# A two-layer attention and expert kernel: the first two weight quarters of each expert stage are loaded a stage earlier

**Profiler page.** The page is one execution under the profiler, slowest core; times in us unless marked ns, Lnnn a source line. Parts: engine busy times, 40 slices in busy tenths (PEclk is TensorE's granted clock), DMA queues, the critical chain, the costliest instruction groups (busy, mean ns, idle before and its releaser), DMA issues. The chain is left out here.

```text
span 3983.6 us, 58721 instructions
## 1 busy us (share of the span) xinstructions
PE 3664.3 (92%) x22074; PEld 3381.2 (85%) x22074; DVE 2503.3 (63%) x4820; ACT 2022.0 (51%) x4025; POOL 226.5 (6%) x183
## 2 busy tenths in 40 slices
PE   7999999999999999883799999689999999998757
PEld 7899999989999999863799999679999999998546
DVE  5477777666666666646444444357777777777545
ACT  4455555555555555511354454346666666665234
POOL 0100000000000000020012112000000000000214
PEclk9999999999999999996899999899999999999769
DMA  6644444444443444232445444342323232321346
GB/s 202 201 142 142 143 141 141 142 141 122 120 116 112 111 113 114 59 106 75 145 125 137 129 135 134 97 158 69 101 70 101 68 101 77 93 72 35 94 146 160
DMA packets 275600, 467.03 MB, mean 117 GB/s; under 512 B 49104, under 2 KB 185424, under 8 KB 263032
## 3 DMA queue, kind: packets, MB, share of 16 engines
q1 hardware_dynamic: 262264, 443.43, 36.7%
q0 software_dynamic: 13056, 19.86, 2.8%
HBM read 290.35 MB, written 101.76 MB: 98 GB/s over the span
## 5 line engine op out<-in xcount | busy, mean ns | idle before, releaser
L68 PE MATMUL a_up<-c_hi,weights 128*128 128x362 f32 (+1 forms) x3072 | 858.6, 334 | 0.1
L874 ACT ACTIVATE a_probs<-a_sc,a_neg_max 100x722 f32<-100x722 f32 x501 | 433.1, 865 | 681.8 <-DVE a_neg_max L958 681.6
L68 PE MATMUL a_up<-weights,c_hi 128*121 128x512 f32 x2304 | 723.5, 395 | 0.0
L68 PEld LDWEIGHTS a_up<-c_hi,weights 128*128 128x128 f32 x3072 | 555.8, 189 | 1.5 <-DVE a_k_low L932 0.9
L68 PE MATMUL a_up<-c_lo,weights 128*128 128x362 f32 (+1 forms) x1536 | 503.6, 328 | 0.0
L68 PEld LDWEIGHTS a_up<-weights,c_hi 128*121 128x121 f32 x2304 | 422.1, 183 | 90.1
L68 PE MATMUL a_up<-weights,c_lo 128*121 128x512 f32 x1152 | 475.0, 412 | 13.1 <-PEq L108 11.4
L958 DVE TENSOR_REDUCE a_neg_max<-a_sc 100x1 f32<-100x722 f32 x501 | 452.7, 904 | 46.7 <-PE a_sc L802 46.5
L858 ACT ACTIVATE a_kx<-a_up,a_bk 128x362 fp32r<-128x362 f32 (+1 forms) x768 | 387.8, 561 | 123.8 <-PE a_up L68 123.6
L810 PE MATMUL a_tp<-ident,a_probs 100*121 100x100 f32 x3072 | 411.4, 271 | 22.4 <-DVE a_probs L950 21.9
L965 DVE TENSOR_TENSOR a_pt<-a_tp,a_pt 121x600 fp32r<-121x600 f32 x512 | 397.8, 777 | 37.2 <-ACT a_pt L880 28.4
(11 more groups left out here) (273 smaller groups left out, 6176.1 us busy)
## 6 DMA issues: line engine op xcount, KB each, us to landing
f_w_raw<-in_L_w SPq DMA_DIRECT2D x80, 1024.0 KB
c_hi<-ctx_parts SPq DMA_DIRECT2D x32, 1452.0 KB, 7.0
c_lo<-ctx_parts SPq DMA_DIRECT2D x32, 1452.0 KB, 12.0
a_q_in<-queries SPq DMA_DIRECT2D x512, 50.0 KB, 2.2
c_raw<-in_ctx_t SPq DMA_DIRECT2D x16, 1452.0 KB, 6.7
ctx_parts<-c_hi SPq DMA_DIRECT2D x16, 1452.0 KB, 5.0
ctx_parts<-c_lo SPq DMA_DIRECT2D x16, 1452.0 KB, 9.0
a_kx<-a_k_low SPq DMA_DIRECT2D x256, 90.5 KB, 2.2
```

The lines of the kernel that those rows point to most:

```text
L68: last = nc.tensor.matmul(out, w, m, start=(first and n == 0), stop=(final and n == len(todo) - 1))
L874: nc.scalar.activation(probs[:, k % 2, 0:NK].rearrange("p (a n) -> p a n", a=2), scores_at(k, last)[0:NQ, :, 0:KH], ACT.Exp, bias=neg_max[ ...
```

**Starting point.**

- median of 3 runs: 3979.24 us (3973.47 to 3985.28)
- the profiled execution: 3985.73 us, span 3983.6 us
- PE busy: 3664.3 us, 92%
- DVE busy: 2503.3 us, 63%
- ACT busy: 2022.0 us, 51%
- DMA, mean over the span: 117 GB/s
- page, DMA issues: load of 50 KB of queries, median from issue to landing: 2.2 us

**Reference program.**

```python
# x: (16, 100, 512), ctx_1024: (16, 722, 512), all float32
x = x + L0_xattn(layernorm(x), ctx_1024, ctx_1024)      # 16 heads of 64
x = x + L0_ffn(layernorm(x))       # 8 experts, FF = 2048, each takes its 400 best tokens
x = x + L1_xattn(layernorm(x), ctx_1024)                # 16 heads of 32
x = x + L1_ffn(layernorm(x))       # 8 experts, FF = 512, each token goes to its best expert

def L0_ffn(x):                     # xt = x as (1600, 512)
    S = sigmoid(xt @ Wg).T
    G, I = top_k(S, 400)
    hid = gelu(einsum('ekh,ehf->ekf', xt[I], W1) + b1[:, None, :])
    out = (einsum('ekf,efh->ekh', hid, W2) + b2[:, None, :]) * G[..., None]
    return zeros_like(xt).at[I.reshape(-1)].add(out.reshape(-1, h))

def L1_ffn(x):                     # C = 1600 / 8 = 200 slots per expert
    gate, idx = max(softmax(x @ Wr + br)), argmax(...)
    combine = gate * one_hot(idx) * one_hot(position in the expert, below C)
    expert_in = einsum('nd,nec->ecd', x, combine)
    h = relu(einsum('ecd,edf->ecf', expert_in, W1) + b1)
    return einsum('ecd,nec->nd', einsum('ecf,efd->ecd', h, W2) + b2, combine)
```

**Change tried.** The raw buffers of the two weight quarters are allocated before `output_stage`. That stage loads quarter 0 (layer 0: 0 and 1) behind its first store, and `route_stage` makes the high parts of quarter 0 on ScalarE, in the SBUF space of the attention weights; layer 1's second quarter (expert 1) is loaded behind the stores of the gated rows and gates. VectorE makes the low parts of quarter 0 at the start of the expert stage. The next load there waits until expert 0's gather has landed, and each gathered tile has a semaphore of its own. Of the expert stages the diff shows `ffn_stage`; `ffn_stage_turned` is changed in the same way.

```diff
 def output_stage(...):
                     sp.dma_start(rows(acc, slice(0, D)), x_all[:]).then_inc(stored, 16)
+                    w1_raw, w2_raw, _, w_early = ahead_w
+                    for q in range(1 if gated else 2):
+                        e, part = divmod(q, w1.shape[2] // TW)
+                        cols = slice(part * TW, (part + 1) * TW)
+                        sp.dma_start(w1_raw[:, q], w1[e, :, cols].rearrange("(c p) n -> p c n", p=P)).then_inc(w_early[q], 16)
+                        sp.dma_start(w2_raw[:, q], w2[e, cols, :].rearrange("(c p) n -> p c n", p=P)).then_inc(w_early[q], 16)
...
 def route_stage(...):
                     sp.dma_start(rows(slice(D, TABLE_W)), gates[:]).then_inc(stored, 16)
+                if gated:
+                    e, part = divmod(1, w1.shape[2] // TW)
+                    cols = slice(part * TW, (part + 1) * TW)
+                    sp.dma_start(w1_raw[:, 1], w1[e, :, cols].rearrange("(c p) n -> p c n", p=P)).then_inc(w_early[1], 16)
+                    sp.dma_start(w2_raw[:, 1], w2[e, cols, :].rearrange("(c p) n -> p c n", p=P)).then_inc(w_early[1], 16)
                 sp.wait_ge(stored, 16 * (3 + 2 * (SLOT_MAX // NQ)))
...
+                act.wait_ge(w_early[0], 32)
+                for raw, high in ((w1_raw, even[0]), (w2_raw, even[2])):
+                    for c in range(DC):
+                        nc.scalar.activation(high[:, c], raw[:, 0, c], ACT.Copy)
...
 def ffn_stage(...):
-                load(0, 0)
-                load(0, 1)
                 def program(e, ep, i, last):
                     for q in range(NQD):
                         u = ep * NQD + q
+                        if e == 0 and q == 0:
+                            for s in range(NS):
+                                sp.wait_ge(gathered[0][s], 16)
                         if not last or u + 2 < 2 * NQD:
                             sp.wait_ge(w1_lo_d, (e * NQD + q + 1) * FQ)
                             sp.wait_ge(w2_lo_d, (e * NQD + q + 1) * FQ)
...
-                        ).then_inc(gathered[par], 16)
+                        ).then_inc(gathered[par][s], 16)
...
-                for c in range(FQ):
-                    w_high(0, 1, c)
                 x_high(0, 0)
...
                 def turn(e):
                     par = e % XR
-                    pe.wait_ge(gathered[par], (e // XR + 1) * (16 * NS))
                     for s in range(NS):
+                        pe.wait_ge(gathered[par][s], (e // XR + 1) * 16)
                         pe.wait_ge(x_lo, e * NS + max(s - 1, 0))
...
 def two_layers_kernel(...):
             with ExitStack() as mid:
+                even = [weights[:, i].rearrange("p (c n) -> p c n", c=DC) for i in range(4)]
+                early_w = Stage(nc, mid, f"e{n}")
+                ahead_w = (early_w.sb("w1_raw", [P, 2, DC, TW], F32), early_w.sb("w2_raw", [P, 2, DC, TW], F32), even,
+                           [early_w.sem(f"w_early{q}") for q in range(2)])
```

More of the change, by code:

```diff
@@ L1006, in _, with output_stage @@
                 batches(program)
-def output_stage(nc, tag, ident, x_rows, weights, T, bo, attended, wg, bg_cols, acc, table, logits_t, logits, gated, keep):
+def output_stage(nc, tag, ident, x_rows, weights, T, bo, attended, wg, bg_cols, acc, table, logits_t, logits, gated, keep, ahead_w, w1, w2):
     x_all, xn, zero, gate, gates, stored = keep
@@ L1236, in _, with route_stage @@
                     last.then_inc(lt_done, 1)
-def route_stage(nc, tag, ident, logits_t, logits, choose, slots, capacity, slot_rows, table, gated, keep):
+def route_stage(nc, tag, ident, logits_t, logits, choose, slots, capacity, slot_rows, table, gated, keep, ahead_w, w1, w2):
     x_all, xn, zero, gate, gates, stored = keep
+    w1_raw, w2_raw, even, w_early = ahead_w
     NS = slots // NQ
@@ L1479, in _, with ffn_stage @@
                     last.then_inc(hot_used, 1)
-def ffn_stage(nc, tag, ident, table, acc, slot_rows, w1, b1_cols, w2, b2, slots, act_func):
+def ffn_stage(nc, tag, ident, table, acc, slot_rows, w1, b1_cols, w2, b2, slots, act_func, ahead_w):
     NS = slots // NQ
@@ L1492, in ffn_stage @@
         st = Stage(nc, ctx, tag)
[L1493 to L1496, removed]
+        w1_raw, w2_raw, even, w_early = ahead_w
+        w1_hi, w1_lo = (even[0], st.sb("w1_hi", [P, DC, FQ * P], F32R)), (even[1], st.sb("w1_lo", [P, DC, FQ * P], F32R))
+        w2_hi, w2_lo = (even[2], st.sb("w2_hi", [P, FQ, D], F32R)), (even[3], st.sb("w2_lo", [P, FQ, D], F32R))
         b1 = st.sb("b1", [P, E * FT], F32)
@@ L1515, in ffn_stage @@
         rows_to_set = st.sem("rows_to_set")
-        rows_set, gathered = st.sem("rows_set"), [st.sem(f"gathered{i}") for i in range(XR)]
+        rows_set, gathered = st.sem("rows_set"), [[st.sem(f"gathered{i}_{s}") for s in range(NS)] for i in range(XR)]
         x_turned, x_hi, x_lo = st.sem("x_turned"), st.sem("x_hi"), st.sem("x_lo")
@@ L1603, in w_high @@
                 def w_high(par, uses, c):
-                    act.wait_ge(w_in[par], uses * 32)
-                    nc.scalar.activation(w1_hi[:, par, c], w1_raw[:, par, c], ACT.Copy).then_inc(w1_hi_d, 1)
-                    nc.scalar.activation(w2_hi[:, par, c], w2_raw[:, par, c], ACT.Copy).then_inc(w2_hi_d, 1)
-                for c in range(FQ):
-                    w_high(0, 1, c)
+                    if uses == 1:
+                        act.wait_ge(w_early[par], 32)
+                    else:
+                        act.wait_ge(w_in[par], (uses - 1) * 32)
+                    nc.scalar.activation(w1_hi[par][:, c], w1_raw[:, par, c], ACT.Copy).then_inc(w1_hi_d, 1)
+                    nc.scalar.activation(w2_hi[par][:, c], w2_raw[:, par, c], ACT.Copy).then_inc(w2_hi_d, 1)
                 x_high(0, 0)
@@ L1641, in w_low @@
                 def w_low(n, par, c):
-                    dve.wait_ge(w1_hi_d, n * FQ + c + 1)
-                    nc.vector.tensor_tensor(w1_lo[:, par, c], w1_raw[:, par, c], f32(w1_hi[:, par, c]),
+                    if n > 0:
+                        dve.wait_ge(w1_hi_d, (n - 1) * FQ + c + 1)
+                    nc.vector.tensor_tensor(w1_lo[par][:, c], w1_raw[:, par, c], f32(w1_hi[par][:, c]),
                                             ALU.subtract).then_inc(w1_lo_d, 1)
-                    dve.wait_ge(w2_hi_d, n * FQ + c + 1)
-                    nc.vector.tensor_tensor(w2_lo[:, par, c], w2_raw[:, par, c], f32(w2_hi[:, par, c]),
+                    if n > 0:
+                        dve.wait_ge(w2_hi_d, (n - 1) * FQ + c + 1)
+                    nc.vector.tensor_tensor(w2_lo[par][:, c], w2_raw[:, par, c], f32(w2_hi[par][:, c]),
                                             ALU.subtract).then_inc(w2_lo_d, 1)
@@ L1705, in second @@
                             rows = slice(s * NQ, (s + 1) * NQ)
-                            ops = three_passes((h_hi[:, f % 2, rows], h_lo[:, f % 2, rows]), (w2_hi[:, par, f], w2_lo[:, par, f]))
+                            ops = three_passes((h_hi[:, f % 2, rows], h_lo[:, f % 2, rows]), (w2_hi[par][:, f], w2_lo[par][:, f]))
                             for k, (w, mv) in enumerate(ops):
@@ L1720, in program @@
                             product(nc, hp[f % 2][:], [
-                                ((w1_hi[:, par, c, cols], w1_lo[:, par, c, cols]), (xe_hi[:, ep, c], xe_lo[:, ep, c]))
+                                ((w1_hi[par][:, c, cols], w1_lo[par][:, c, cols]), (xe_hi[:, ep, c], xe_lo[:, ep, c]))
                                 for c in range(DC)]).then_inc(h_done, 1)
@@ L1730, in _, with ffn_stage_turned @@
                 experts(program)
-def ffn_stage_turned(nc, tag, ident, table, acc, slot_rows, w1, b1_cols, w2, b2_cols, slots, act_func):
+def ffn_stage_turned(nc, tag, ident, table, acc, slot_rows, w1, b1_cols, w2, b2_cols, slots, act_func, ahead_w):
     NS = slots // NQ
@@ L1765, in ffn_stage_turned @@
         rows_to_set = st.sem("rows_to_set")
-        rows_set, gathered = st.sem("rows_set"), [st.sem(f"gathered{i}") for i in range(2)]
+        rows_set, gathered = st.sem("rows_set"), [[st.sem(f"gathered{i}_{s}") for s in range(NS)] for i in range(2)]
         x_turned, x_hi, x_lo = st.sem("x_turned"), st.sem("x_hi"), st.sem("x_lo")
@@ L1952, in turn @@
                 def turn(e, par, gathers):
-                    pe.wait_ge(gathered[par], gathers * (16 * NS))
                     for s in range(NS):
+                        pe.wait_ge(gathered[par][s], gathers * 16)
                         pe.wait_ge(x_lo, e * NS + max(s - 1, 0))
@@ L1979, in second @@
                             cols = slice(c * P, (c + 1) * P)
-                            ops = three_passes((w2_hi[:, par, f, cols], w2_lo[:, par, f, cols]), (h_hi[:, f % 2], h_lo[:, f % 2]))
+                            ops = three_passes((w2_hi[par][:, f, cols], w2_lo[par][:, f, cols]), (h_hi[:, f % 2], h_lo[:, f % 2]))
                             for k, (w, mv) in enumerate(ops):
@@ L2055, in two_layers_kernel @@
```

(6 more changed lines are left out.)

**Outcome.** Run time stayed within half a per cent, down by 0.35%.

In 12 runs of each, the changed kernel took 3969.87 us at the median (3963.92 to 3979.91) and the kernel before 3985.84 us (3973.47 to 3990.6). The ratio is 0.9965, with a 95% interval of 0.9955 to 0.9975: faster by 0.35%, or 13.9 us of the 3979.24 us that the prediction started from (9.9 to 17.9 us). The two medians alone differ by 16.0 us. The median of before in this larger set lies 6.6 us above the 3979.24 us of its first three runs. Of the experiments' runs, one of the kernel with one wait for all tiles took 12503 us, with a granted clock of 0.279 (0.955 to 0.96 in its other runs); its ratio leaves that run out, its median of ten counts it.

What follows compares the result with a forecast made beforehand. TensorE was taken to bound most of the span, except where it waits at the start of the two expert stages. The terms 9 + 7 = 16 us, taken from 3979.2, gave 3963 us, range 3953 to 3973.

Steps and rivals of the forecast that it cites:

- the two idle stretches of TensorE: Start of each expert stage: TensorE waits for the first gather and first weights' split; only these gaps shrink, 16 us together.
- counter-case: Both layers: the gather needs its 8 us even alone; only the weight split leaves the path, about 4 us each, giving 3971 us.
- The landing of a gather tile: Layer 0's expert stage: estimated 3 us from last issue to landing, a little above the 2.2 us of a 50 KB load.
- Layer 0's term: Start of layer 0's expert stage: first product near 1918.6 instead of 1927.64, a gain of 9 us.
- Layer 1's term: Start of layer 1's expert stage: first product at 3857 instead of 3864.26, a gain of 7 us.
- the 2 us added: Layer 1: product at 3857, not 3855, because the second quarter's 2 MB probably still move during the gather.
- What was charged nothing: Earlier stages: early loads lie where transfers have room, ScalarE's extra copies follow its own work; no cost charged.
- the split of the weights, made ahead: Expert stages: splitting the first weights ahead leaves the path; about 4 us in each layer if only that leaves.
- The rest of the span: Everything behind the two gaps should shift as it is, with no gain or loss of its own.

**Why the prediction was right, and where its terms were off.**

The prediction put the whole gain into the two idle stretches of TensorE ahead of the expert stages, 9 us in layer 0 and 7 us in layer 1, and gave 3963 us with 3953 to 3973. Measured were 3969.87 us and a ratio of 0.9965 (0.9955 to 0.9975), a gain of 13.9 us. The mechanism and the gain held; that the time lies 6.9 us above the forecast is mostly the baseline, whose median in 12 runs is 6.6 us above the one the forecast started from. The time alone would not have decided: the prediction's counter-case, in which the gather needs about 8 us even alone, gave 3971 us. The traces and the runs with parts put back decide.

**The main cause.** The first product comes 8.2 us sooner after the choice of tokens in layer 0 (22.1 us before, 13.9 us after) and 9.0 us sooner in layer 1 (29.6 and 20.6 us), since expert 0's gather now ends with hardly a load beside it and the first weights are already there. The larger part is the quiet gather: with the second quarter loaded beside the gather again, and the next load not waiting for it, these stretches grew by 5.3 and 4.5 us, 9.8 of the 17.2 us, and the kernel lost most of its gain, with a ratio to before of 0.9992 (0.9979 to 1.0004). What is left, 2.9 and 4.5 us, falls by difference to the earlier arrival of the first quarter and to the semaphore of each tile; no run delayed that arrival alone. With layer 1 put back as it was before and layer 0 left changed, its stretch returned to 30.0 us and the ratio was 0.9983 (0.9971 to 0.9995): each layer carries about half.

**The landing of a gather tile.** It was taken as 3 us from the last issue, by estimate, and measured 3.0 us in layer 0 and 2.7 us in layer 1, against 8.1 us and 7.4 us before. The Trainium skill ("DMA: Bandwidth & Descriptors", Anatomy of one DMA) gives about 2.0 us fixed and 436 GB/s for a GpSimd transfer; by that, a tile of 100 rows of 2080 bytes, 208,000 bytes, needs an estimated 2.5 us. The trace, at 2.7 to 3.0 us from the end of the issue, is 0.2 to 0.5 us above that estimate for a gather that has the transfers nearly to itself; in company, at 7.5 us (layer 0's first tile, with the second quarter loaded beside it), it is three times that. With 2.7 to 3.0 us measured, that counter-case is out.

**Layer 0's term was mis-sized by 0.8 us** (9 said, 8.2 measured). The prediction left GpSimd's issues of the gather as they were. With the copy of the row numbers ahead of them they ran from 1907.15 to 1913.57 before, 6.4 us, and from 1909.06 to 1916.24 after, 7.2 us: the second and third took 1.30 and 1.49 us while VectorE subtracted the weights' low parts, against 1.03 and 1.01 us before with VectorE idle. The kernel before:

```profile
1907.15 0.19 POOL L1818 COPY f_rows_from<-slot_rows 100x4 uint32<-100x4 uint32 x1 [69.25 <-POOLq L108]
1908.38 1.22 POOL L1821 DMA_INDIRECT f_xg<-table,f_rows_from  x1 [1.05 <-issue]
1909.91 1.03 POOL L1821 DMA_INDIRECT f_xg<-table,f_rows_from  x1 [0.31 <-issue]
1911.24 1.01 POOL L1821 DMA_INDIRECT f_xg<-table,f_rows_from  x1 [0.30 <-issue]
```

The Trainium skill ("SBUF — State Buffer", Who interferes with whom) says that a VectorE instruction with two SBUF inputs contends with a GpSimd instruction that reads SBUF; the trace shows such an overlap with these longer issues, though the first issue took 1.22 us in both kernels, beside the subtractions after and without them before. In layer 1 the second issue grew from 1.03 to 1.44 us beside the subtractions, and took 1.03 us again with layer 1 put back, where VectorE subtracts later. No run moved the subtractions alone.

**Layer 1's term was mis-sized by 2 us** (7 said, 9.0 measured). A gather alone was to allow the product 20.3 us after the choice, at 3855 in the times of before, and that came (20.6 us). The step that failed was the 2 us added because the second quarter, standing behind the stores of the gates, would still move during the gather and hold it up. It did move: the windows of the kernel after (us, busy time of PE, weight loads, DVE, ACT and POOL with counts, granted clock, DMA share, GB/s) show 401 GB/s just at the start of the stage, and then far less.

```profile
3845.00:3848.00 3.00, 0.00 (x0) 0.00 (x0) 3.00 (x6) 0.00 (x0) 1.76 (x2) 0.50 1.05 401
3848.00:3851.00 3.00, 0.72 (x4) 0.62 (x4) 1.72 (x3) 0.00 (x0) 2.11 (x3) 0.50 0.56 160
3851.00:3854.00 3.00, 1.43 (x7) 0.92 (x6) 1.15 (x2) 1.01 (x2) 1.81 (x4) 0.50 0.46 125
```

The rest of it was through soon after 3848, about when the last tile's issue ended (3848.8), and that tile landed as if alone, 2.7 us later. Loaded only at the start of the stage, the same quarter did hold the gather up: the stretch grew by 4.5 us.

The two errors run opposite ways, 0.8 us too much and 2 us too little; that they partly cancel in the sum (16 us said, 17.2 us in the traces) is luck.

**What was charged nothing cost nothing that shows.** The prediction charged nothing for the early loads and for ScalarE's early copies. They lengthen no stretch ahead of layer 0's choice clearly: layer 0's choice ended at 1905.6 us before and at 1903.6 to 1907.5 us in the five changed kernels, of which four load both quarters early and one only quarter 0. From layer 1's choice to the first copy of row numbers in its expert stage passed 11.7 us before and 11.6 us after, although a load now stands behind the gates. With one traced execution of each kernel, a cost of a few us can't be excluded. The copies also bring nothing: with them moved back into the expert stage the stretches stayed at 13.9 and 20.6 us and the ratio was 0.9962. In the prediction the split of the weights, made ahead, was part of what left the path; once the weights arrive early, the split hides behind the gather wherever it is made. The semaphore per tile, which the prediction didn't price by itself, is worth 2.9 us in layer 0 and 0.6 us in layer 1 by the trace of a kernel with one wait for all tiles; the times don't resolve that (a ratio of 0.9966).

**The rest of the span** was to shift as it is. It did so only on average: behind layer 1's first product the profiled executions took 119.3 us before and 113.3 us after, but 118.4 us with only the copies moved and 110.5 us with one wait for all tiles, and the work between layer 0's first product and layer 1's choice took from 1905.8 to 1911.8 us. These differences follow no edit consistently, and the gain in the timed runs, 13.9 us, needs none of them beside the 17.2 us of the two stretches.

**What to carry to other kernels.**

Where a stage starts with a small gather that the first product waits for, look at what else is issued with it: loads that are needed only later made it land after 7.5 us instead of 2.7 us here, so send them a stage ahead or behind the gather, and let its tiles be taken one by one. When a stretch of idle time goes, check what made it up by putting one part back at a time: here ScalarE's early copies of the weights were worth nothing that shows.

**What the runs showed of the hardware that was not expected.**

- A gather tile of 208 KB landed 2.7 to 3.0 us after its issue with hardly a load beside it and 7.5 us after it beside loads that brought the transfers to 297 to 368 GB/s, so the gathered rows did not pass the loads.
- An issue on SyncE's queue took 11.39 us: that of the first load behind the store of the gates, which writes 32 bytes into each row of the table; the one after it took 0.51 us, as the timeline of the kernel after shows. The same load took 11.42 and 11.41 us with one wait for all tiles and with the copies moved back. That the small pieces are the reason is not shown.

```profile
3819.82 10.25 SPq L1384 DMA_DIRECT2D table<-k_gates  x1
3830.12 11.39 SPq L1388 DMA_DIRECT2D e_w_raw<-in_L_w  x1
3841.55 0.51 SPq L1389 DMA_DIRECT2D e_w_raw<-in_L_w  x1
3844.76 0.35 SPq L1561 DMA_DIRECT2D f_b<-in_L_b  x1
```

- The part behind layer 1's first product was long in those executions in which GpSimd's issues of the scatter, which adds an expert's rows to the output, took 3.92 us instead of 1.6 to 2.7: three such issues where the part took 118.4 to 119.3 us (the kernel before, layer 1 put back, the copies moved back), one at 113.3 us (the kernel after), none at 110.5 us (one wait for all tiles) and 111.1 us (loads beside the gather). What makes an issue long was not tried and stays open. A usual and a long one in the kernel before:

```profile
3895.01 1.93 POOL L1588 DMA_INDIRECT out<-f_y_val,f_rows_to  x1 [0.30 <-issue]
...
3905.57 3.92 POOL L1588 DMA_INDIRECT out<-f_y_val,f_rows_to  x1 [2.34 <-DVE f_y_val L1673]
```
